# A reordered opening: where the second group of waves is swapped, where x and the weights are measured, and when the second ramp runs

## What was changed

The second group's swap goes from TensorE to two transfers on the sync engine's queue, issued behind the eight first loads of `toep`. GpSimd starts the second ramp only once group 0's filters are split (`k_split`). On VectorE the largest x of tile 0 and its scale come after the filters of group 0, the sum of the weights' squares gets a function of its own, and two of the `w_lo` splits come ahead of `weigh_waves(1)`. On ScalarE the squares run in one row, and three `w_hi` splits come ahead of tile 1's `x_hi`.

```diff
@@ sync
                     sp.dma_start(toep[:, t, :, h], src).then_inc(early[t][h], 16)
 
+            swap_waves(1)
+
@@ gpsimd
             multiply_ramp(0)
+            pool.wait_ge(k_split, 1)
             multiply_ramp(1)
@@ scalar
             square_w(0)
             turn_waves(0)
-            square_w(1)
-            square_w(2)
+            for k in range(1, BLOCKS):
+                square_w(k)
             split_x(0, 0)
-            for k in range(3, BLOCKS):
-                square_w(k)
             damp_waves(1)
             turn_waves(1)
+            for k in range(W_EARLY):
+                split_w(k)
             split_x(1, 1)
-            for k in range(BLOCKS):
+            for k in range(W_EARLY, BLOCKS):
                 split_w(k)
@@ tensor, convolve
-                    if isinstance(t, int) and t == 0 and h == 2:
-                        swap_waves(1)
@@ tensor
             pe.wait_ge(consts_set, 1)
-            sum_tops(0, 0)
             swap_waves(0)
             pe.wait_ge(sizes_set, 1)
             pe.matmul(k_bound_sum, ones[:], k_sizes[:], start=True, stop=True).then_inc(bound_done, 1)
             sum_waves(0)
             sum_reach(0)
+            sum_tops(0, 0)
+            pe.wait_ge(w_square_set, 1)
             pe.wait_ge(x_chain, 1)
+            pe.matmul(w_sum, ones[:], w_square[:], start=True, stop=True).then_inc(w_sum_done, 1)
+            pe.wait_ge(w_scale_set, 1)
             sum_tops(1, 1)
-            pe.wait_ge(w_square_set, 1)
-            pe.wait_ge(x_chain, 4)
-            pe.matmul(w_sum, ones[:], w_square[:], start=True, stop=True).then_inc(w_sum_done, 1)
@@ vector, weigh_waves
-                if later(g, 2):
-                    dve.wait_ge(swap_in, 32 * g - 32)
+                if later(g, 1):
+                    dve.wait_ge(swap_in, 32 * g)
                     swapped = swapped_sb[:]
                 else:
-                    dve.wait_ge(swap_done, g + 1)
+                    dve.wait_ge(swap_done, 1)
                     swapped = swapped_early
@@ vector
-            def scale_w():
-
+            def sum_w():
                 dve.wait_ge(w_squares_set, BLOCKS)
                 with nc.allow_low_precision(reason="a bound, of which the exponent is used"):
                     dve.tensor_reduce(w_square[:], w_squares[:], AX.X, ALU.add).then_inc(w_square_set, 1)
+
+            def scale_w():
+
                 dve.wait_ge(w_sum_done, 1)
@@ vector
-            top_x(0, 0)
             wrap_phases(0)
...
             weigh_waves(0)
-            scale_x(0, 0)
...
             take_kernels(0)
+            top_x(0, 0)
+            scale_y(0)
+            scale_x(0, 0)
+            sum_w()
+            top_x(1, 1)
+            scale_w()
+            unscale_y(0)
             split_x(0, 0)
-            top_x(1, 1)
-            scale_y(0)
-            wrap_phases(1)
             scale_x(1, 1)
...
-            scale_w()
-            unscale_y(0)
+            wrap_phases(1)
             finish_waves(1)
+            for k in range(W_EARLY - 1):
+                split_w(k)
             weigh_waves(1)
             split_x(1, 1)
-            for k in range(W_EARLY):
-                split_w(k)
+            split_w(W_EARLY - 1)
```

## The computation

```
mask   = (arange(1024) < length[:, None])
K      = 2 * real(einsum('hn,hnl->hl', Cs, exp(dtA[:, :, None] * arange(1024))))   # 64 filters from 64 waves each
y      = irfft(rfft(x * mask, 2048) * rfft(K, 2048))[..., :1024]                    # causal convolution
y      = (y + x * mask * D[:, None]) * mask                                        # x: (32, 64, 1024)
scores = y @ gate_w.T + gate_b                                                     # 4 ranks: 8, 16, 32, 64
lora   = y @ A[:r].T @ B[:, :r].T        for the rank r with the highest score
out    = x + (y @ W.T + b) + lora                                                  # W: (1024, 1024)
```

## Baseline

| what | value |
|---|---|
| median of 3 runs | 351.97 us (350.77 to 352.59) |
| the profiled execution | 352.15 us, of which the span of the profile is 350.2 us |
| TensorE matmul (PE) busy | 308.2 us, 88% |
| VectorE (DVE) busy | 217.0 us, 62% |
| ScalarE (ACT) busy | 98.5 us, 28% |
| GpSimd (POOL) busy | 24.5 us, 7% |
| chain of waits that ended last | PE 84%, DVE 13% |
| first eight loads of `toep` | 512 KB each, 9.5 us median from issue to landing |
| later swaps of waves by DMA | 64 KB each, 2.4 us median from issue to landing |

### Its profile

One profiled execution on the slowest core, in us unless ns is written; L12 is line 12 of the kernel. 1 busy time (PEld: TensorE's weight loads), 2 busy tenths in 40 slices (PEclk: granted clock), 3 DMA queues, 4 the chain that ended last, 5 costly groups with the idle time before them and its releaser, 6 DMA issues.

```text
span 350.2 us, 7507 instructions
## 1 busy us (share of the span) xinstructions
PE 308.2 (88%) x2870; PEld 233.0 (67%) x2870; DVE 217.0 (62%) x631; ACT 98.5 (28%) x141; POOL 24.5 (7%) x53
## 2 busy tenths in 40 slices
PE   0116681999999999999999999999999999999995
PEld 0013671587877778686969686868777786868663
DVE  6995789657665666567565767476656554534232
ACT  1779830232323232313040312223232020201000
POOL 5220310000200020002000110002000000000000
PEclk9999986799999999999999999999999999999998
DMA  7919701869191938365654748292919292823011
GB/s 270 414 41 247 293 1 58 222 221 342 47 347 61 302 128 291 128 229 205 214 209 157 277 133 290 80 350 65 354 45 314 92 325 96 280 81 122 2 61 60
DMA packets 31485, 65.26 MB, mean 186 GB/s; under 512 B 6506, under 2 KB 7914, under 8 KB 31468
## 3 DMA queue, kind: packets, MB, share of 16 engines
q1 hardware_dynamic: 31468, 65.03, 53.6%
HBM read 55.55 MB, written 8.68 MB: 183 GB/s over the span
## 4 chain that ended last, share of the span: by engine, by line
PE 84%; DVE 13%; issue 1%; DMA 1%; POOL 0%; ACT 0%; DVEq 0%; ACTq 0%
PE lin L536 52%; PE conv L520 25%; PE lin L555 4%; DVE w_lo L613 3%; PE lin L577 1%; PE k_sums L499 1%; DVE x_lo L765 1%; DVE x_top L747 1%; DMA rate<-rates 1%; PE z_turned L547 0%; DVE ex_p L613 0%; DVE kern L717 0%; DVE y L613 0%; DVE sm_n L613 0%; DVE phase L681 0%
## 5 line engine op out<-in xcount | busy, mean ns | idle before, releaser
L536 PE MATMUL lin<-w_hi,y_hi 128*128 128x364 f16 x384 | 122.9, 320 | 0.1
L536 PE MATMUL lin<-w_hi,y_lo 128*128 128x364 f16 x384 | 122.6, 319 | 0.0
L536 PE MATMUL lin<-w_lo,y_hi 128*128 128x364 f16 x384 | 122.6, 319 | 0.0
L520 PE MATMUL conv<-x_hi,toep 128*128 128x256 f16 (+7 forms) x1024 | 102.5, 228 | 4.1 <-DVE y L613 4.1
L520 PE MATMUL conv<-x_lo,toep 128*128 128x256 f16 (+7 forms) x512 | 95.7, 227 | 0.0
L520 PEld LDWEIGHTS conv<-x_hi,toep 128*128 128x128 f16 x1024 | 79.6, 98 | 8.4 <-issue 4.5
L435 ACT ACTIVATE y_hi<-y 128x1024 f16<-128x1024 f32 x16 | 16.9, 1057 | 146.1 <-DVE y L613 146.1
L613 DVE SCALAR_TENSOR_TENSOR y<-conv,y_scale,mask 128x256 f32<-128x256 f32 x64 | 27.8, 479 | 41.0 <-PE conv L520 40.9
L536 PEld LDWEIGHTS lin<-w_hi,y_lo 128*128 128x128 f16 x384 | 37.5, 98 | 22.7 <-issue 0.8
L536 PEld LDWEIGHTS lin<-w_hi,y_hi 128*128 128x128 f16 x384 | 37.5, 98 | 21.1 <-issue 1.2
L536 PEld LDWEIGHTS lin<-w_lo,y_hi 128*128 128x128 f16 x384 | 37.7, 98 | 20.7 <-issue 0.8
(11 more groups left out here) (157 smaller groups left out, 261.9 us busy)
## 6 DMA issues: line engine op xcount, KB each, us to landing
toep<-kernels SPq DMA_DIRECT2D x14, 2048.0 KB, 9.3
xc<-x_cols SPq DMA_DIRECT2D x16, 512.0 KB, 4.2
res<-x_rows SPq DMA_DIRECT2D x16, 512.0 KB, 9.3
out<-res SPq DMA_DIRECT2D x15, 512.0 KB, 3.1
w_raw<-weights SPq DMA_DIRECT2D x4, 1092.0 KB, 8.2
toep<-kernels SPq DMA_DIRECT2D x8, 512.0 KB, 9.5
swapped<-wave SPq DMA_DIRECT2D x12, 64.0 KB, 2.4
res<-lora_b SPq DMA_DIRECT2D x1, 512.0 KB, 12.7
```

The costliest lines, as they stand in the source:

```text
L520: mm = pe.matmul(conv[h // 2][:, h % 2, d:BLOCKS], toep[:, u, part, h, d * P:(d + 1) * P], x[:, u, h, 0:n], start=(d == 0 and part == 0 an ...
L536: mm = pe.matmul(lin[c][:, 0:CH], first[:, u, k], second[:, k, c * CH:(c + 1) * CH], start=(k == 0 and first is y_hi and second is w_hi), ...
```

## On the chip

The edit cost 0.63% of the run time.

The changed kernel takes 353.66 us (median of 5 runs, 353.41 to 355.02) against 351.51 us before (5 runs): a ratio of 1.0063, 95% interval 1.0035 to 1.0091. It is slower by about 2.2 us. The execution that was profiled took 355.02 us, 1.4 us above the median, so the profile's span (353.1 against 350.2 us) shows a little more than the medians do.

What follows compares the result with a forecast made beforehand. VectorE was taken to bound the opening; `mode_im` 2 to 2.9 us later, against 2.8 us of `w_lo` already done, gave a net gain of 0 to 0.8 us. Forecast 351.2 us, range 348.3 to 352.6 us.

Steps and rivals of the forecast that it cites:

- the opening is worth what VectorE's queue shifts: Opening, up to `linear(0)` at 60.09 us: the change is worth the shift of VectorE's queue; TensorE's later work stays the same.
- two `w_lo` splits, worth 2.8 us, fill the wait: VectorE's 5.31 us wait for TensorE's swap, ahead of `mode_im`: two `w_lo` splits fill it, worth 2.8 us.
- VectorE is ready at about 36.5 us: VectorE ahead of `mode_im`: ready at about 36.5 us, then waits again for the swap.
- the filters come 0.6 to 1.2 us forward: VectorE's early queue: taking the scale of x out brings filters and `toep` loads 0.6 to 1.2 us forward.
- the swap lands at 39.5 to 40.3 us: Swap queued behind 4.2 MB of loads: lands at 39.5 to 40.3 us, so `mode_im` starts 2 to 2.9 us later.
- near 400 GB/s until 40 us: DMA during the `toep` loads: the rate stays near 400 GB/s until 40 us, with the swap queued behind them.
- The 2 KB load that took 12.1 us behind large ones: DMA profile before the change: a 2 KB load behind large ones landed only after 12.1 us, cited for the swap's landing.
- the net is a gain of 0 to 0.8 us: Whole kernel: `mode_im` 2 to 2.9 us later, 2.8 us of `w_lo` already done; net gain between 0 and 0.8 us.
- The `x_top` that now costs time in the queue: `x_top` of tile 0 on VectorE: free before while the phases were made, now costs some 1.2 us in the queue.
- the wait for the later sine: ScalarE's sine comes behind a later wrap: about 0.8 us of wait.
- it ends slower if the swap lands at 42 us: Slow case: VectorE idles over 5 us, 1.2 us more queue work, 353.8 us; chance of slower by over 0.5% 0.09.
- the gain is 3.7 us, to 348.3 us, if the swap overtakes the loads: Fast case: swap overtakes the `toep` loads, `mode_im` starts near 36.5 us, gain 3.7 us, kernel 348.3 us.

## Looking back

### Why the prediction was wrong

The main cause: the changed kernel is slower because the swap of group 1's waves, taken off TensorE, reaches VectorE only at 42.80 us. Its two transfers were issued at 33.1 and 33.7 us behind eight loads of `toep` (4.2 MB), six of which had not landed yet, and VectorE stood idle for 6.46 us. Against 351.71 us for the kernel before, the changed kernel with the swap back on TensorE and all else kept took 350.04 us (ratio 0.9958); with the same transfers issued ahead of half of the loads, 350.01 us; and the kernel before with this swap alone moved to the transfers, 358.95 us.

- **That the opening is worth what VectorE's queue shifts: right for the changed kernel, but not in general.** There the first `linear` moved from 60.09 to 62.57 us, 2.48 us, and the medians by about 2.2 us. With the swap back on TensorE, VectorE had the first tile's `y` done 4.06 us earlier than before (41.68 against 45.74 us), but the first `linear` came only 1.71 us earlier and the median fell by 1.67 us: there VectorE waits for ScalarE (3.47 us ahead of `y_lo`).
- **That two `w_lo` splits, worth 2.8 us, fill the wait, and that VectorE is ready at about 36.5 us: right.** They took 2.62 us, and it was ready at 36.37 us.
- **That the filters come 0.6 to 1.2 us forward, because the scale of x leaves the queue: right in size.** The first load was issued 1.12 us earlier. Not all of it is the scale of x: two small VectorE operations fell from 0.45 and 0.54 us to 0.17 us each. GpSimd's second ramp ran beside them before and no longer does; that it was the cause is not shown, since no run moved the ramp alone.
- **That the swap lands at 39.5 to 40.3 us: wrong, and this is the step that failed.** The mechanism, a small transfer held up behind the loads, was right; its size was not. It landed at 42.80 us, so `mode_im`, the VectorE operation that needs it, started 5.39 us later than before, not 2 to 2.9. The prediction dated the end of the loads by the DMA rate, near 400 GB/s until 40 us. But in the same row the rate goes on with 229 and 73 GB/s to 43 us (a load of x issued at 31.98 us shares in it), and the kernel before's last load of `toep`, issued at 31.3 us, took 12.2 us and landed at 43.5 us. Moved forward by 1.12 us that is 42.4 us; in the changed kernel it landed at 42.3 us and the swap's second half at 42.80. The 2 KB load that took 12.1 us behind large ones, which the prediction names, would have put the swap, issued near 33 us, at about 45 us; the prediction took the early end. The swap's first half did land at 39.9 us; the second, issued 0.6 us after it, needed 2.9 us more.
- **That the net is a gain of 0 to 0.8 us: wrong by that step.** 5.39 us of delay less 2.89 us of `w_lo` already done is a loss of 2.50 us. The forecast of 351.2 us took the whole of the 0.8 us. The `x_top` that now costs time in the queue (1.21 us) and the wait for the later sine (0.86 us) were sized rightly: with them, but without the late swap, the kernel is faster than before.
- **That it ends slower if the swap lands at 42 us, then at 353.8 us, with a chance of 9 in 100: the case that came.** It was held too unlikely. That its 353.8 us lies so near the 353.66 us measured is partly luck: it adds 1.8 us to 351.97 us, and the runs added 2.2 us to 351.51 us.
- **That the gain is 3.7 us, to 348.3 us, if the swap overtakes the loads: wrong in its price.** In the kernel with the swap issued ahead of half of the loads, `mode_im` started at 36.28 us, as this case assumes, but the kernel took 350.01 us, 1.7 us less than before. The prediction followed VectorE's queue alone. ScalarE, which has to split `y` next, was busy until 42.53 us in the kernel before already, and the later sine puts its whole queue 1.57 us back (31.55 against 29.98 us); so VectorE, done with `y` at 42.04 us, waited 3.11 us for ScalarE's `y_hi`. With the swap on ScalarE's queue its second half landed at 40.69 us, and the kernel took 352.35 us, within the noise of before.

### What to carry to other kernels

A small transfer on the critical path should be issued before the bulk loads, not behind them; here the same 64 KB transfers took 2.2 to 2.4 us with four loads issued ahead of them and 6.8 to 9.1 us with eight, and holding the other four loads back cost nothing (350.01 us, against 350.04 us with the swap on TensorE). The swap's 0.54 us of multiplication on TensorE in the kernel before, an engine that had room there, is cheap beside that. To date a landing, take the issue of the last load plus its own time to landing (in the kernel before 31.3 + 12.2 = 43.5 us), not the end of the high rate (40 us). And when one wait is removed, look for the next engine in line: here, with the swap back on TensorE, `mode_im` came 6.55 us earlier than in the changed kernel and ScalarE took back 2.4 of them.

### What the runs showed that was not expected

- Issued on ScalarE's queue and not behind the loads on the sync engine's, the later transfer of the swap took 7.1 us instead of 9.1, while the loads were in flight; a load of x of 512 KB had moved ahead of it, so what the queue alone is worth is not shown.
- Of two equal transfers issued 0.6 us apart behind the same loads, the second landed 2.9 us after the first (39.9 and 42.8 us); in the kernel with the swap alone moved they took 8.9 and 11.6 us.
- On one and the same queue the first transfer of the swap landed (39.9 us) before the last two loads that had been issued ahead of it (40.8 and 42.3 us): the order of landing was not the order of issue.
- With the swap early (back on TensorE, or ahead of half of the loads) ScalarE became the engine that is waited for: VectorE waited 3.5 and 3.1 us for `y_hi`, against 1.1 us before.
- VectorE operations on 16 elements per partition took 0.45 and 0.54 us while GpSimd's ramp ran (from 20.79 us) and 0.17 us without it; in the changed kernel, where the ramp starts at 22.66 us, a two-element operation at 24.07 us took 0.38 us instead of 0.17. Other operations beside the ramp kept their time: the four `kern` took 0.98 us beside it and 0.97 without. The Trainium skill, page "GPSIMD Engine Reference", section "Key points", says that GpSimd shares its SBUF interfaces with VectorE, with contention for VectorE instructions that have two SBUF inputs or run in a 2-port mode. The 0.54 us operation has two such inputs; for the other two no row shows the mode, and no run here set the ramp apart by itself.
